# Preparing the second batch inside the first batch's rounds of attention, in a transformer layer on one core

### What is the reference?

```python
x = L0_attn_x                                   # (2, 2048, 256), float32
x = x + layernorm(attn(layernorm(x)))
x = x + layernorm(ffn(layernorm(x)))

def attn(x):                                    # 16 heads of 16
    q, k, v = x @ Wq, x @ Wk, x @ Wv
    q = rope(rmsnorm(q, q_norm_w)); k = rope(rmsnorm(k, k_norm_w))
    s = q @ k.T / sqrt(16) + causal
    return (softmax(s) @ v) @ Wo

def ffn(x):                                     # ternary weights, 256 -> 1024 -> 1024 -> 1024 -> 256
    h = silu((x @ w1.T) * w1_s) * ((x @ w2.T) * w2_s)
    h = gelu((h @ h1.T) * h1_s); h = gelu((h @ h2.T) * h2_s)
    return (h @ w3.T) * w3_s
```

### What does the change do?

Batch 0 alone is prepared first, in 16 unrolled tiles and from the last piece of 512 tokens to the first. Batch 1 is prepared by `prep_second`, four tiles in each of the first four rounds of attention, on the engines that run attention. Preparation and attention are one block; the general attention moves into a branch behind them. v of both batches is padded to 32 columns a head and goes through DRAM (`v_all`), and each round loads its v in four pieces. The output of attention has one PSUM bank in place of two (the other, bank 7, serves the preparation). The work on the weights of the feed-forward part is cut in quarters.

```diff
+X_AT = (4, 8, 12, 16)
+TQ_AT = (23, 26, 29, 32)
+ROOT_AT = 44
...
+        first = prep(nc, g, ...)
+        heads = attention(nc, g, x, wo, wffn, ..., qk_parts, v_all, attn_t, first)
         with nc.Block() as block:
             @block.sync
             def _(sp):
+                first.sync(sp)
+                heads.sync(sp)
...
+def prep_second(nc, g, s_, x, qk_parts, v_all, p_pp, bank_free):
...
+    def put_xn(pool, u, j):
+        pool.tensor_scalar(xn[:, j % 2], x_t[:, j], norm[:, 0, j:j + 1], norm[:, 1, j:j + 1], ALU.mult,
+                           ALU.add).then_inc(xn_ready, 1)
+    def put_rc(pool, u, j):
+        pool.tensor_tensor(rc[:, j], ra[:], rb[:], ALU.add).then_inc(rc_ready, 1)
+    def put_rd(pool, u, j):
+        pool.tensor_tensor(rd[:, j % 2]..., rc[:, j]..., ri[:, j]..., ALU.mult).then_inc(rd_ready, 1)
+    def put_rstd(pool, u):
+        pool.tensor_tensor(norm[:, 0], mv[:, :, 1], g.eps[:, 2:3].to_broadcast([P, TG]), ALU.pow)...
+    def square(act, u, j):
+        nc.scalar.activation(sq[:], p_pp, ACT.Square).then_inc(sq_ready, 1)
+    def root(act, u):
+        nc.scalar.activation(rms[:], ms[:], ACT.Sqrt, bias=g.eps[:, 1:2], scale=1.0 / HD).then_inc(rms_ready, 1)
+    def tensor(pe, u, t, first):
+        if t in X_AT:
+            turn_x(pe, u, X_AT.index(t), first)      # 2 transposes of xn
+        if t - 1 in X_AT:
+            make_qk(pe, u, X_AT.index(t - 1))        # 2 matmuls, 128x512
+        if t - 3 in X_AT:
+            make_v(pe, u, X_AT.index(t - 3))         # 2 matmuls, 128x256
+        if t in TQ_AT:
+            turn_qk(pe, u, TQ_AT.index(t))           # 4 transposes of rd
...
 def attention(...):
-        p_o = [ctx.enter_context(nc.psum_tensor(f"p_o{i}", [P, QW], F32)) for i in range(2)]
+    p_o = bank[6]
+    second = prep_second(nc, g, g.mid, x, qk_parts, v_all, bank[7], bank_free)
...
+    def tensor(pe):
+        def body(u, first, last, more):
+            for i in range(0, NGR, 2):
                 for k in range(i, i + 2):
                     ...scores...
+                if more:
+                    second.tensor(pe, u, i // 2, first)
                 for k in range(i, i + 2):
                     ...values...
+        pe.wait_ge(prepared.v_ready, prepared.n)
+        scores(0, 0)
+        prepared.turn_qk(pe, prepared.n - 2)
+        scores(0, 1)
+        prepared.turn_qk(pe, prepared.n - 1)
+        scores(0, 2)
+        body(0, True, False, True)
+        with pe.Fori(1, H // QH) as u:
+            body(u, False, False, True)
+        with pe.Fori(H // QH, NU - 1) as u:
+            body(u, False, False, False)
+        body(NU - 1, False, True, False)
...
+    def scalar(act):
+        def body(u, more):
+            for i, (qt, banks, ends) in enumerate(GROUPS):
                 ...exponential of group i...
+                if more and i - 6 in [2 * t for t in X_AT]:
+                    second.square(act, u, X_AT.index((i - 6) // 2))
+                if more and i == ROOT_AT:
+                    second.root(act, u)
...
+    def vector(dve):
+        with dve.Fori(0, H // QH) as u:
+            round_weights(u, 0)
+            second.put_xnT(dve, u, 0)
+            second.turn(dve, u, 0)
+            round_weights(u, 1)
+            second.put_v(dve, u, 0)
+            second.put_xnT(dve, u, 1)
+            second.turn(dve, u, 1)
+            round_weights(u, 2)
+            second.put_v(dve, u, 1)
+            second.put_xnT(dve, u, 2)
+            second.turn(dve, u, 2)
+            round_weights(u, 3)
+            second.put_v(dve, u, 2)
+            second.put_xnT(dve, u, 3)
+            copy_o(u, 0)
+            second.turn(dve, u, 3)
+            invert(u, 0, 0, 1)
+            second.put_v(dve, u, 3)
+            invert(u, 0, 1, 3)
+            norm_o(u, 0)
+            second.inverse(dve, u)
+            second.next_stats(dve, u, 0)
+            second.split(dve, u, 0)
...
+        with dve.Fori(H // QH, NU - 1) as u:
+            body(u, False)                           # pieces and weights only
```

More of the change, by code:

```diff
@@ L216, in build @@
         g.V = work("V", [P, TPB, QH, STRIP])
[L219 to L228, removed]
+        g.o_sb = [work(f"o_sb{i}", [P, QW]) for i in range(2)]
+        g.den = work("den", [P, QW])
+        g.o_norm = [work(f"o_norm{i}", [P, QW]) for i in range(2)]
+        g.staged = work("staged", [P, W_CHUNK])
+        probs_at = work.at
+        g.probs = [work(f"probs{i}", [P, 2 * QW]) for i in range(NPB)]
+        g.mid = Arena(nc, weights_at + H // QH * W_CHUNK * 4)
+        after = Arena(nc, work_at)
         g.Wo = after("Wo", [P, DC, D])
@@ L241, in build @@
         g.xfT = after("xfT", [P, DC, QW])
[L242 to L324, removed]
@@ L325, in prep @@
+        first = prep(nc, g, Arena(nc, weights_at), g.mid, Arena(nc, work.at), Arena(nc, probs_at), x, wq, wk, wv,
+                     qw, kw, cos, sin, qk_parts, v_all)
+        heads = attention(nc, g, x, wo, wffn, w1s, w2s, h1s, h2s, w3s, qk_parts, v_all, attn_t, first)
         with nc.Block() as block:
@@ L391, in _ @@
-                peeled(pool, NG, body)
+                first.gpsimd(pool)
+                heads.gpsimd(pool)
             @block.scalar
             def _(act):
-                def half_std(half):
-                    ts = slice(2 * half * TG, 2 * (half + 1) * TG)
-                    act.wait_ge(var_ready, half + 1)
-                    nc.scalar.activation(std[:, ts], mv[:, ts, 1], ACT.Sqrt, bias=eps[:, 0:1]).then_inc(std_ready, 1)
-                act.wait_ge(eps_ready, 2)
-                half_std(0)
@@ new lines, in rotate @@
+def rotate(nc, qk, ra, rb, t1, t2):
+    half = HD // 2
+    qk4, ra4, rb4 = (t.rearrange("p (k h d) -> p k h d", k=2, d=HD) for t in (qk, ra, rb))
+    nc.vector.tensor_tensor(ra4, qk4, t1.unsqueeze(2).to_broadcast([P, 2, H, HD]), ALU.mult)
+    for a in range(2):
+        ins = nc.vector.tensor_tensor(
+            rb4[:, :, :, a * half:(a + 1) * half], qk4[:, :, :, (1 - a) * half:(2 - a) * half],
+            t2[:, :, a * half:(a + 1) * half].unsqueeze(2).to_broadcast([P, 2, H, half]), ALU.mult)
+    return ins
@@ new lines, in attention, with sem, bank_free, sum_flags @@
+def attention(nc, g, x, wo, wffn, w1s, w2s, h1s, h2s, w3s, qk_parts, v_all, attn_t, prepared):
+    QT, KT, V, kq_in, v_in, passed, bank = g.QT, g.KT, g.V, g.kq_in, g.v_in, g.passed, g.bank
+    ctx = g.ctx
+    def sem(name):
+        return ctx.enter_context(nc.semaphore(name))
+    o_sb, den, o_norm, staged, probs = g.o_sb, g.den, g.o_norm, g.staged, g.probs
+    p_s = [g.psum[:, 2 * QW * i:2 * QW * (i + 1)] for i in range(NSB)]
+    p_o = bank[6]
+    w_in = sem("w_staged")
+    w_step = sem("w_step")
+    scores_ready = sem("scores_ready")
+    probs_ready = sem("probs_ready")
+    masked = sem("masked")
+    probs_used = sem("probs_used")
+    o_copied = sem("o_copied")
+    den_ready = sem("den_ready")
+    rden_ready = sem("rden_ready")
+    o_ready = sem("o_ready")
+    o_out = [sem(f"o_out{i}") for i in range(2)]
+    NDMA = 16 * 16
+    def bank_free(pe):
+        pe.wait_ge(prepared.lo_ready, prepared.n)
+    second = prep_second(nc, g, g.mid, x, qk_parts, v_all, bank[7], bank_free)
+    p_flag = bank[2][0:1, 0:1]
+    s_in = sem("s_in")
+    ones_ready = sem("ones_ready")
+    worst_ready = sem("worst_ready")
+    summed = sem("summed")
+    def sum_flags(pe):
+        pe.wait_ge(worst_ready, 1)
+        pe.wait_ge(ones_ready, 1)
+        pe.matmul(p_flag, g.worst[:], g.ones[:], start=True, stop=True).then_inc(summed, 1)
+    def put_flag(dve):
+        dve.wait_ge(summed, 1)
+        nc.vector.scalar_tensor_tensor(out=g.fine[0:1, :], in0=p_flag, scalar=0.0, in1=g.qk_small_f[0:1, :],
+                                       op0=ALU.is_le, op1=ALU.mult)
+    first = mix_first(nc, g, x, attn_t, [bank[0], bank[1]], "_m", sum_flags, put_flag)
+    def sync(sp):
+        for s in range(2):
+            sp.nop().then_inc(o_out[s], 64)
+        second.start_sync(sp)
+        def load_weights(chunk):
+            wait_apart(sp, passed, w_step, at(chunk, WSTEPS, WSTEPS))
+            sp.dma_start(staged[:], wffn[chunk]).then_inc(w_in, 16)
+        def load_qk(u, piece):
+            wait_apart(sp, passed, scores_ready, at(u, NGR, LAST[piece] + 1))
+            load_pair_piece(sp, qk_parts, QT, KT, u + 1, piece, kq_in[piece])
+        def store_o(u, i, load):
+            piece = NQT - 1 - i
+            b, quad = u // (H // QH), u % (H // QH)
+            wait_apart(sp, passed, o_ready, at(u, NQT, i + 1))
+            if load:
+                load_v_piece(sp, v_all, V, u + 1, piece, v_in[piece])
+            for h in range(QH):
+                sp.dma_start(attn_t[b].rearrange("(q h d) t -> q h d t", h=QH, d=HD)[
+                    quad, h, :, piece * QW:(piece + 1) * QW],
+                    o_norm[i % 2][h * STRIP:h * STRIP + HD, :]).then_inc(o_out[i % 2], 16)
+        load_weights(0)
+        with sp.Fori(0, H // QH) as u:
```

(267 more changed lines are left out.)

1418 lines of the change are left out of this document (711 added, 707 removed).

### Where does the old version spend its time?

The page is one execution under the profiler, slowest core; times in us unless marked ns, Lnnn a source line. Parts: engine busy times, 40 slices in busy tenths (PEclk is TensorE's granted clock), DMA queues, the critical chain, the costliest instruction groups (busy, mean ns, idle before and its releaser), DMA issues. The chain is left out here.

```text
span 1395.8 us, 25169 instructions
## 1 busy us (share of the span) xinstructions
PE 1323.1 (95%) x7554; PEld 829.7 (59%) x7554; DVE 740.0 (53%) x1340; ACT 754.4 (54%) x1019; POOL 201.1 (14%) x394
## 2 busy tenths in 40 slices
PE   5996699999999999999499999999999999999996
PEld 3664233333333333333388888888888888888885
DVE  5986035446374534343673573845628466383633
ACT  3765599999999999999231221312213122231311
POOL 2675122222231313221000000000000000000000
PEclk9998699999999999999799999999999999999999
DMA  5467324343433223320210010100101001010000
GB/s 147 151 203 230 112 63 136 111 122 102 131 99 116 78 89 98 91 78 5 61 53 0 1 46 0 45 0 0 45 0 45 0 7 38 0 45 0 0 16 17
DMA packets 72220, 90.19 MB, mean 65 GB/s; under 512 B 17120, under 2 KB 49504, under 8 KB 70752
## 3 DMA queue, kind: packets, MB, share of 16 engines
q1 hardware_dynamic: 71088, 88.16, 21.2%
q10 hardware_dynamic: 1072, 1.31, 0.3%
HBM read 62.16 MB, written 27.26 MB: 64 GB/s over the span
## 5 line engine op out<-in xcount | busy, mean ns | idle before, releaser
L989 ACT ACTIVATE probs<-p_sc 128x1024 f32<-128x1024 f32 (+1 forms) x576 | 505.8, 1024 | 9.3 <-PE p_sc L1009 6.5
L1028 PE MATMUL p_o<-probs,V 128*32 128x512 f32 (+3 forms) x2560 | 326.4, 542 | 0.0
L1009 PEld LDWEIGHTS p_sc<-QT,KT 64*128 64x128 f32 x1280 | 113.2, 187 | 254.4 <-ACT probs L989 224.7
L1009 PE MATMUL p_sc<-QT,KT 64*128 64x512 f32 (+3 forms) x1280 | 226.9, 423 | 20.2 <-ACTq L982 15.8
L1476 ACT ACTIVATE temp<-bank,S_scales 128x512 f32<-128x512 f32 x128 | 86.6, 688 | 293.4 <-PE bank L1402 291.0
L1402 PE MATMUL bank<-ha_s,Wr 128*128 128x512 f32 x1024 | 240.6, 396 | 0.0
L1402 PE MATMUL bank<-hb_s,Wr 128*128 128x512 f32 x1024 | 240.2, 395 | 0.0
L1402 PEld LDWEIGHTS bank<-ha_s,Wr 128*128 128x128 f32 x1024 | 192.9, 188 | 44.8
L1402 PEld LDWEIGHTS bank<-hb_s,Wr 128*128 128x128 f32 x1024 | 192.1, 188 | 45.0
L1078 DVE COPY o_sb<-p_o 128x512 f32<-128x512 f32 x32 | 22.0, 688 | 287.7 <-PE p_o L1028 287.7
L947 POOL TENSOR_SCALAR_AFFINE_SELECT probs<-probs 128x256 f32<-128x256 f32 (+1 forms) x288 | 112.2, 408 | 393.3 <-ACT probs L989 385.6
(11 more groups left out here) (98 smaller groups left out, 898.5 us busy)
## 6 DMA issues: line engine op xcount, KB each, us to landing
QT<-qk_parts SPq DMA_DIRECT2D x256, 64.0 KB, 2.3
KT<-qk_parts SPq DMA_DIRECT2D x256, 64.0 KB, 2.2
staged<-wffn SPq DMA_DIRECT2D x11, 1024.0 KB, 4.8
qk_parts<-hi SPq DMA_DIRECT2D x32, 256.0 KB, 2.4
qk_parts<-lo SPq DMA_DIRECT2D x32, 256.0 KB, 2.7
X<-x SPq DMA_DIRECT2D x4, 1024.0 KB, 7.6
attn_t<-o_norm SPq DMA_DIRECT2D x128, 32.0 KB, 1.6
at_in<-attn_t SPq DMA_DIRECT2D x8, 512.0 KB, 3.7
```

What stands on the lines that cost most here:

```text
L989: nc.scalar.activation(probs[i % NPB][:, 0:n], p_s[i % NSB][:, 0:n], ACT.Exp).then_inc(probs_ready, 1)
L1009: ins = pe.matmul(p_s[i % NSB][:, n * QW + c:n * QW + c + w], KT[rows, h // 2, kb * P:(kb + 1) * P], QT[rows, h // 2, qt * QW + q0:qt * QW ...
L1028: ins = pe.matmul(p_o[order % 2][h * STRIP:(h + 1) * STRIP, q0:q0 + w], V[:, kb, h, :], probs[i % NPB][:, n * QW + c:n * QW + c + w], star ...
```

### How fast was the old version?

| | |
|---|---|
| time, median of 3 runs | 1396.66 us (1396.36 to 1400.55) |
| the profiled execution: time, span | 1397.56 us, 1395.8 us |
| PE, DVE, ACT, POOL busy | 1323.1, 740.0, 754.4, 201.1 us |
| exponentials (L989), 576 of them | 505.8 us busy, 9.3 us idle before them |
| first exponential starts | 153.3 us |
| the tile loop of `prep` | about 29 to 136 us |
| attention ends, feed-forward part is steady | about 670 us, about 700 us |

### What was predicted before the run?

The prediction took ScalarE to bound the attention rounds, with a quarter of TensorE's time as slack. Its terms summed as 1397 - 74 + 22 + 16 + 2 = 1363 us, between 1334 and 1394.

### Faster or slower?

New time over old: 1.059, so slower.

The changed kernel takes 1479.94 us (1478.08 to 1482.52) against 1396.51 us before: a ratio of 1.059, 95% interval 1.057 to 1.062. It is slower by 83 us.

What follows compares the result with a forecast made beforehand.

Steps and rivals of the forecast that it cites:

- the strongest way to the other side: Attention rounds: TensorE has almost no slack and waits in order; near 20 us a round, 80 in all, 1403 us; slower 0.08.
- the 3 us for the clock: Start of attention: TensorE would no longer start at half clock after the drain, giving 3 us more.
- a quarter of its time: Attention rounds: TensorE's assumed slack beside ScalarE, some 15 us of a 64 us round.
- four tiles of 15.6 us: First four rounds: TensorE's added preparation, 3.9 us a tile, just fills the assumed slack; queueing starves ScalarE another 4 us a round.
- The attention rounds are bound by ScalarE: Attention rounds: ScalarE, 196.94 us busy of 200, sets the pace; TensorE's weight loads wait 202.0 us for exponentials in 460 us.
- The gain at the front: Before attention: 16 tiles (54 us) and drain (about 17 us) go; exponentials start 71 us earlier, near 82 us.
- The root: Four rounds with preparation: ScalarE's root changes its function, perhaps 3 us with the way back.
- The single output bank: Attention output: one bank in place of two costs 2 us in the rounds without preparation.

### Why was the prediction wrong?

The time forecast was 1363 us and faster; it is 1479.94 us and slower. The mechanism that was named as the strongest way to the other side, a TensorE with almost no slack, is the one that took place. It was priced at 1403 us, and a slower kernel had a chance of 0.08. The 77 us beyond its price are three other things: the exponentials started 9 us later than forecast and the 3 us for the clock didn't come, the first four rounds and the start of attention grew by 109 us and not by 80 (a hole in round 0, in which TensorE stands still for 17 us, is a part of them), and the three late rounds, 4 to 6, which have no preparation in them, grew by 35 us.

- **Main cause.** TensorE had no room for the work that was moved under attention. The forecast took a quarter of its time, 15 us of a 64 us round, for slack, and let four tiles of 15.6 us fill it. With the exponentials of the kernel before cut by half, a round fell from 63.9 to 61.6 us only, so the slack was 2.3 us. A round with the preparation of four tiles of batch 1 is 86.5 us, and 65.1 when the preparation is left out: 21.4 us a round.
- **What the 21.4 us are.** TensorE's busy time in such a round, with the root's stop taken out, is 78.7 us against 64.0 without preparation: 14.7 us. The 64.0 still hold the slack; against the 61.5 us that TensorE was busy with halved exponentials the added work is some 17 us, so the 15.6 us of the forecast were nearly right. The root's stop is 4.4 us, measured by a kernel with a linear function in its place. Some 2 us are left, and in the trace TensorE waits 2.5 us a round for VectorE's copies in front of the tiles' matmuls. Products of batch 1 that are only 64 columns wide took off 6.9 us of TensorE's busy time but 4.0 us of the round, since the wait for the copy of v grew by 2.7; without most of the work on the weights between the tiles as well, the round was 8.3 us shorter. No run left out the weights alone.
- **The step that failed.** "The attention rounds are bound by ScalarE", from 196.94 us busy of 200 and 202.0 us of weight loads waiting for exponentials. Both engines were near their limit, and the wait was no slack: the load of the scores' weights waits 0.84 us for an exponential while the value matmuls ahead of it run 1.06 us, and TensorE's matmuls have no gap there. With ScalarE's work cut by half that wait was still 204.9 us over the run, after 224.7, while ScalarE waited 203.2 us for TensorE.
- **The gain at the front.** The exponentials were to start 71 us earlier, at 82 us. They start at 91.4, 61.9 us earlier. The size was off by 9 us: the trace has ScalarE waiting 12.0 us, in two places, for the store of padded v to DRAM, which would do for the cause, but no run isolated it. The 3 us for TensorE's clock didn't come either: from the first exponential to the first output of round 0 the granted clock was 0.83 over 34.5 us before, and 0.84 over 37.5 us in the kernel without batch 1's preparation. The part was right in kind, and that kernel kept it and took 1378.84 us.
- **The root.** It was put at about 3 us a round with the way back; the exponentials do stop for 3.0 us. What was missed is what follows on TensorE: it stands idle 2.8 us, and then the granted clock is 0.64 over 8.1 us, a mixture of the full 2.4 GHz and the half, 1.2 GHz (0.52 over the first 6.1 us, 1.00 behind them). One round later the same 2.8 us of idle time are followed by 0.79 over 8.2 us. The round gets 4.4 us shorter without the root's stop. The Trainium skill, in "ScalarE: Activation LUTs", section "What ACT_TABLE_LOAD costs", gives 1283 ns for a load and 1380 ns of drain for every switch. The trace has the 1.28 us, and both switches with the root fit in 3.03 us, so the drain isn't seen here. In "TensorE: Matmul & The Clock Gate", Part 1, the Trainium skill says that "the default state is throttled, and activity releases the throttle"; the trace agrees, with 0.64 behind the idle time and 1.00 in the kernel without it.
- **The single output bank and the weights behind piece 2.** The bank was priced at 2 us for all late rounds together. A round with one bank and v through DRAM took 65.1 us against 63.9, so the price was of the right order. But the late rounds grew by 11.5 us each. There 8.6 us of weights stand on VectorE between piece 2 and the copy that frees the only bank, and TensorE waits 9.0 us in each of three rounds; behind it the granted clock is 0.74 over 10 us. The kernel before had no weights in that place: the change moved them there, out of the rounds that took the preparation. The forecast had no term for it. Moving those weights one piece earlier, where the kernel before had its second chunk, brought a late round from some 75.5 to 68.8 us. Whether two banks would have hidden the wait, no run shows.
- **The hole in round 0.** Not forecast. VectorE's first instruction of the round waits 28.4 us for a chunk that is asked for at 112 us, and TensorE waits 17 us for the copy behind it. Asking for the chunk first of all brought round 0's first output from 154.8 to 138.2 us. With both repairs of the weights the kernel took 1447.78 us, still 52 us over before.

### What carries over to other kernels?

Two engines that both look full may share very little free time, whichever of them carries the name of the bound. Before work is moved under a stage, halve the work of the engine that is said to bind: if the other one then runs without gaps, what the stage takes is what that engine needs, and the difference is all that can be filled. When a buffer pair becomes one buffer, or other work changes its place, read what stands ahead of the copy that frees the buffer in that engine's order. And when several engines run one fixed order, one late load at its head stops them all.

### What did the runs show of the hardware?

A stop of only 2.8 us on TensorE was followed by 8.1 us at a mean granted clock of 0.64, and in the next round by 8.2 us at 0.79; with the 3.0 us pause on ScalarE removed the round was 4.4 us shorter. A stop of 9.0 us was followed by 10 us at 0.74. A value block of eight packed matmuls took 1.06 us ahead of it and 1.93 us behind it. Halving the columns of an exponential brought it from 1024 ns on average over all forms to 571 ns, and the kernel's time didn't move: 1396.65 us against 1396.05.
